# Attention loop: the second unit of key turns behind the dense products on TensorE, its copy in the next couple on ScalarE

### What is the reference?

```python
x = x + einsum('bct,bcd->bdt', x, w0[subject])          # layers 0 and 1: a 32x32 mix per sequence
x = x + einsum('bct,bcd->bdt', x, w1[condition])
# layer 2: paged attention, window of 128 keys, 8 query heads, 4 key heads of 32
q, k, v = rms_rope(x @ Wq.T), rms_rope(x @ Wk.T), x @ Wv.T
k_blocks, v_blocks = write_new_rows(k_blocks, v_blocks, k, v)
scores = einsum('bghtd,bgsd->bghts', q, k_all) * SCALE
p = softmax(where(allowed, scores, -inf))
x = x + einsum('bghts,bgsd->bghtd', p, v_all) @ Wo.T
# layer 3: a dense product and an adapter of rank 16 per sequence
x = x + x @ W.T + s_b * ((x @ A_b.T) @ B_b.T)
```

### What does the change do?

On TensorE the second unit of a couple stands behind `project` or `final` and no longer ahead of it. On ScalarE the copy of that unit is no longer the last of its couple; it stands in the next couple, behind `heads_out` and ahead of the exponentials. The amount of work is the same.

```diff
@@ ScalarE, period(o, k)
                 if not first:
                     heads_out(c - 1, 1 - par, m)
+                if k % CPG in (1, 2) and not (known and group >= GROUPS):
+                    unit_out(group, (k // CPG + 1) % 2, 2 * (k % CPG) - 1)
                 if not last:
                     exps(c + 1, 1 - par, 0)
                 if units:
                     unit_out(group, (k // CPG + 1) % 2, 2 * (k % CPG))
                 if not last:
                     exps(c + 1, 1 - par, 1)
                 probT_out(c, par)
-                if units:
-                    unit_out(group, (k // CPG + 1) % 2, 2 * (k % CPG) + 1)
@@ TensorE, period(o, k)
                 probs_T(c, par)
-                if units:
-                    unit(group, (k // CPG + 1) % 2, 2 * (k % CPG) + 1)
                 if not (known and m < 1):
                     if par == 0:
                         project(m - 1)
                     else:
                         final(m - 1)
+                if units:
+                    unit(group, (k // CPG + 1) % 2, 2 * (k % CPG) + 1)
```

### Where does the old version spend its time?

How to read it: one execution, slowest core, us unless ns; L and a number is a source line. 1 busy time by engine, 2 the same in 40 slices (tenths; PEclk the granted TensorE clock), 3 DMA queues, 4 the chain that set the end, 5 groups by cost and what they waited for, 6 DMA issues and landing times.

```text
span 520.9 us, 15812 instructions
## 1 busy us (share of the span) xinstructions
PE 377.7 (73%) x5312; PEld 300.4 (58%) x5312; DVE 342.9 (66%) x1430; ACT 252.9 (49%) x869; POOL 249.2 (48%) x507
## 2 busy tenths in 40 slices
PE   0006399955606665754877988999999999999996
PEld 0005388834405544533666776777777777777775
DVE  8909505666806657652666577777888778787782
ACT  0003145522102222222766577777777777777772
POOL 4200000000377730003585688877788887888720
PEclk9999779999867858655598899999999999999999
DMA  8887914000132256300166668888998888998600
GB/s 296 287 302 221 373 15 23 2 1 0 35 108 80 86 127 179 97 0 0 40 155 159 174 181 185 196 205 193 196 198 207 211 213 185 196 207 210 160 25 22
DMA packets 86777, 74.85 MB, mean 144 GB/s; under 512 B 33796, under 2 KB 83108, under 8 KB 84566
## 3 DMA queue, kind: packets, MB, share of 16 engines
q1 hardware_dynamic: 81046, 42.79, 32.4%
q0 software_dynamic: 5696, 31.62, 22.6%
HBM read 74.20 MB, written 28.34 MB: 197 GB/s over the span
## 4 chain that ended last, share of the span: by engine, by line
issue 36%; PE 25%; POOL 12%; DMA 10%; ACT 8%; DVE 7%; POOLq 1%; ACTq 0%; DVEq 0%
PE probT_bank L1054 8%; POOL hide L466 7%; DMA kvbuf<-in_kv,wincol 7%; ACT rope L646 4%; PE out_bank L1174 4%; PE probT_bank L1150 3%; DMA kvbuf<-new_scratch,wincol 2%; DVE early L821 2%; PE score_banks L1109 2%; PE keys_bank L1095 2%; PE out_bank L1161 2%; PE out_bank L1175 2%; PE out_bank L1168 1%; DVE ss L813 1%; ACT window L640 1%
## 5 line engine op out<-in xcount | busy, mean ns | idle before, releaser
L466 POOL TENSOR_SCALAR hide<-kpos,boundc 128x128 f32<-128x128 f32 (+1 forms) x192 | 125.0, 651 | 17.7
L646 ACT ACTIVATE rope<-rope,negm 128x176 f32<-128x176 f32 x256 | 110.4, 434 | 5.7 <-DVE negm L938 5.1
L949 DVE TENSOR_SCALAR rope<-rope,rinv 128x176 f32<-128x176 f32 x256 | 75.8, 338 | 4.5
L1054 PE MATMUL probT_bank<-wts,xres 128*128 128x256 f32 x128 | 48.1, 542 | 42.1 <-DVE early L821 40.6
L938 DVE CUSTOM_DVE_ANT_0 rope<-score_banks,hide 128x176 f32<-128x176 f32 x256 | 71.6, 334 | 10.3 <-issue 10.3
L1054 PEld LDWEIGHTS probT_bank<-wts,xres 128*128 128x128 f32 x128 | 32.4, 264 | 53.5 <-DVE early L821 45.3
L1020 PE MATMUL score_banks<-xres,work 128*128 128x256 f32 x64 | 21.1, 466 | 53.0 <-DMA work<-mix_scratch 46.2
L509 POOL MEMSET window<- 128x2048 f32 x1 | 1.8, 1805 | 113.5 <-DVE rope L767 113.5
L646 ACT ACTIVATION_READ_ACCUMULATOR rope<-rope,negm 128x1 f32 x256 | 48.6, 190 | 0.0
L1150 PE MATMUL probT_bank<-rope,window 128*32 128x64 f32 x2048 | 43.0, 224 | 5.0 <-ACT rope L655 3.8
L1020 PEld LDWEIGHTS score_banks<-xres,work 128*128 128x128 f32 x64 | 14.1, 234 | 55.6 <-issue 53.6
(11 more groups left out here) (151 smaller groups left out, 799.3 us busy)
## 6 DMA issues: line engine op xcount, KB each, us to landing
value_scratch<-kvbuf SPq DMA_DIRECT2D x16, 768.0 KB
window<-value_scratch SPq DMA_DIRECT2D x16, 512.0 KB, 10.0
xres<-in_x SPq DMA_DIRECT2D x4, 1024.0 KB, 7.7
new_scratch<-kvbuf SPq DMA_DIRECT2D x2, 2048.0 KB, 14.6
out<-early SPq DMA_DIRECT2D x32, 128.0 KB
window<-value_scratch SPq DMA_DIRECT2D x32, 96.0 KB, 8.6
new_scratch<-window SPq DMA_DIRECT2D x1, 2048.0 KB, 9.0
wts<-in_weights SPq DMA_DIRECT2D x1, 1280.0 KB, 12.9
```

The lines of the kernel that those rows point to most:

```text
L466: g.tensor_scalar(hide[:, slot, at:at + n], kpos[:, of], boundc[:, slot, k:k + 1], NEG, op, ALU.mult).then_inc(s["hide"], 1)
L646: ins = a.activation(prob[:, par, P_AT[h]:P_AT[h] + KEYS], prob[:, par, P_AT[h]:P_AT[h] + KEYS], ACT.Exp, bias=negm[:, par, h:h + 1], scal ...
L949: ins = v.tensor_scalar(prob[:, par, at], prob[:, par, at], rinv[:, par, h:h + 1], None, ALU.mult)
L1054: ins = t_.matmul(psKV[i % 2][:, 256 * (n % 2):256 * (n % 2) + 256], xres[:, n, P * c:P * c + P], wqkvT[:, c, 0:256], start=(c == 0), stop ...
```

### How fast was the old version?

| | |
|---|---|
| median of 3 runs | 524.09 us (523.93 to 528.65) |
| profiled execution, its own time | 522.76 us |
| profiled execution, span | 520.9 us |
| busy share of the span: TensorE, VectorE, ScalarE, GpSimd | 73%, 66%, 49%, 48% |
| TensorE transposes of keys (L1095) | 256, so 64 units of four |
| scores of a couple, first of a group, to the same of the next group | start at 403.21 and at 419.21 us |

### Faster or slower?

Slower: a run takes 0.57% more time than it did.

| | before | after |
|---|---|---|
| median of 20 runs | 522.82 us (519.94 to 528.65) | 525.99 us (521.07 to 528.25) |
| ratio, with its 95% interval | 1 | 1.0057 (1.0032 to 1.0081) |
| profiled execution, its own time | 522.76 us | 524.43 us |
| first to last scores of the loop in the profile | 247.08 to 505.98 us, 258.9 us | 242.78 to 507.75 us, 265.0 us |

The change costs 0.57%, 3.0 us of 522.8, with an interval of 1.7 to 4.2 us. One profile against one other is a blunt measure here: the loop of the profiled execution after started 4.3 us earlier and lasted 6.1 us longer, though nothing ahead of it had changed.

The account below looks back on a forecast made before the run. TensorE was taken to set the pace of the attention loop. Per round -0.47 - 0.20 + 0.87 + 0.33 = +0.53 us, over 15 rounds about +8 us on 524.1: 532 us, range 527.5 to 537.

Parts of the forecast that it names:

- the first couple's wait that the moved turns fill: First couple: TensorE's 0.47 us wait for ScalarE's copy of the first unit, filled by turning behind the dense products.
- the multiplication by all fifteen rounds: Attention loop: +0.53 us a round, taken for the 15 rounds with such turns, gives about +8 us on 524.1.
- The two costs: Per round: a new wait of about 0.87 us in the second couple, about 0.33 us in the third.
- The main cause of the slowdown: Second couple: first unit waits for the copy behind the heads copy, some 1.45 us after the values; about 0.87 us new.
- The late probability copy in the third couple: Third couple: moved copy stands ahead of the exponentials, delaying the probability copy, which has no slack; about 0.33 us.
- The waits that the moved turns fill: First and second couple: TensorE's waits of 0.47 and 0.20 us for the copy are filled, about 0.67 us a round.
- The other side: Copy behind the heads copy costs TensorE nothing; only 0.67 us a round is left: 514 us; faster by over 1%: 0.06.

### Why the direction was right and the size was wrong

The forecast was 532 us, 8 us more than the 524.09 us of the first three runs. Measured are 525.99 us against 522.82, 3.0 us more. A round is a group of four couples; its first two couples each turn two units of the next group's keys. Two steps failed: the size of the first couple's wait that the moved turns fill, and the multiplication by all fifteen rounds. The two costs were sized right. Another 1.3 us of the distance between 532 and 525.99 is the base, 524.09 in place of 522.82.

**The main cause of the slowdown.** In the new order ScalarE's copy of the first couple's second unit stands behind the heads copy, which waits for the values products of the second couple, and the keys bank has one buffer. So TensorE waits 0.73 to 1.1 us there before its next turns. With that one copy back at the end of its own couple, the rest of the change as it is, no such wait is left, the second couple takes 4.59 in place of 5.53 us, and the kernel took 520.35 us, beside 522.35 for the kernel before on the same chip. The forecast was 0.87 us for this; measured are 0.94 us in the length of the couple, and 1.47 us from the start of the values to the turns where 1.45 was forecast. This step held.

**The late probability copy in the third couple.** Forecast 0.33 us a round on the values that wait for it, because the copy ahead of it had no slack. Measured 0.31: the fourth couple took 4.12 us with only TensorE's order changed, 4.43 with the whole change, and the values' wait grew from 0.21 to 0.53 us. This step held too.

**The waits that the moved turns fill.** The forecast took 0.47 us for the first couple and 0.20 for the second, the idle times that the rows print. The second held: the couple took 4.76 us before, and 4.55 with only TensorE's order changed and a third of GpSimd's masks left out, where no gather holds the turns up. The first was mis-sized, and this is the largest error of the forecast: the couple fell from 4.13 to 3.42 us, 0.71, so 0.24 us a round was left out. The idle time counts from the end that the row prints for the matmul before. Two pairs of probability turns show how far off that is, the first in the kernel before:

```profile
405.12 0.38 PE L1135 MATMUL probT_bank<-ident,rope 128*128 128x128 f32 x2
```

and the same place after, where nothing waits:

```profile
404.21 0.38 PE L1135 MATMUL probT_bank<-ident,rope 128*128 128x128 f32 x2
...
404.43 1.06 PE L1161 MATMUL out_bank<-early,wts 128*128 128x128 f32 x8
```

Without a wait the next work starts 0.22 us after the start of these two, not after 0.38. The turns before the change started at 405.97, 0.85 us after 405.12, so 0.63 us were to be had and not 0.47; the remaining 0.08 us is the closer spacing of the turns and the dense products in their new order. The Trainium skill says this of the rows, in "Perfetto Trace Analysis", section "Tensor Engine Instruction (MATMUL, LD_WEIGHTS)": the profiler estimates the end of a TensorE instruction from its size and a delay, and does not observe it. The trace agrees: the printed length is 0.38 us, and the next work starts after 0.22.

With these sizes a round costs -0.71 - 0.20 + 0.94 + 0.31 = +0.34 us by the separate kernels, and +0.37 by the sum of the four couples in the traces before and after (medians of 11 rounds each, 15.95 and 16.32). The forecast was +0.53; over fifteen rounds that difference is 2 to 3 us.

**Fifteen rounds.** The forecast multiplied the cost of a steady round by all rounds that have such turns. The first four are not steady rounds: they lasted 73.7 us before and 73.9 after in the two profiles, where four steady ones take 64. There the change cost 0.2 us and not the 1.5 of four times 0.37. With a third of GpSimd's masks left out those rounds fell to 66.7 us in the kernel before, so GpSimd and its gathers have a part in their length. TensorE's clock has one too: the granted clock of the four rounds was 0.73, 0.87, 0.96 and 1.00 of full speed before, 0.65, 0.92, 1.00 and 1.00 after, and 0.74, 1.00, 1.00 and 1.00 with the lighter GpSimd, and for the same instructions of the second round TensorE was busy 17.6 us before and 15.0 with the lighter GpSimd. How much each gives is open, and 0.2 us is the difference of one profile and one other. With the lighter GpSimd the change cost 5.0 us in the same four rounds (71.8 and 66.7), 3.3 of it in the first three, so its cost there is not nil by nature. Eleven rounds at 0.37 us and 0.2 us for the first four are 4.3 us; measured are 3.0 (1.7 to 4.2). The profile of a steady stretch was carried over to rounds with another limit.

**The other side.** That the copy behind the heads copy might cost nothing, with 514 us as the outcome, did not happen, and even without the late copies 514 would not have been reached. With only TensorE's order changed the kernel took 519.71 us beside 522.35, since GpSimd issues gathers every 16.0 us and TensorE waited 7.1 us for them from 320 to 500 us. With a third of GpSimd's masks left out those waits were gone, and the same order ran 15.0 us a round and 508.37 us, beside 514.35 for the kernel before with the same lighter GpSimd.

Still open: the distance between 4.3 us and the median's 3.0, and why the rounds of the whole change from the fifth on vary from 16.0 to 17.9 us with the full GpSimd, and with the lighter one, past its fifth, only from 15.9 to 16.3. The longest has a wait of 1.8 us for the second gather. In the two profiles those eleven rounds differ by 5.9 us (176.1 and 181.9), not by 4.1.

### What carries over to other kernels?

When an evacuation of a single-buffered PSUM bank moves, ask what now stands ahead of it in its engine's list: here a copy that hangs on the products of the same couple turned a slack copy into a wait of 0.8 us. Measure a TensorE gap from start to start against the same pair without a wait, as the idle time that a row printed was a quarter too small here (0.47 us for 0.63). And before a gain per round is multiplied by the rounds, look whether they are all alike, and for the other engine that runs at nearly the same pace without waiting for TensorE: here it capped the gain of TensorE's new order.

### What did the hardware show beyond the forecast?

GpSimd, at 48% of the span, was a floor right beside TensorE at 73%. Its share says little; the distance between its gathers says it. Over the last eight rounds that was 15.9 to 16.1 us in all six kernels with the full masks, though TensorE's round was 15.4 to 16.7 us by the medians, and 15.2 us with only TensorE's order changed once a third of the masks was gone. The Trainium skill, in "Perfetto Trace Analysis", section "GPSIMD Engine Instruction", advises to time this engine's instructions by the spacing of their starts and not by the reported lengths. No run here tests the lengths; the spacing is what showed the floor.

VectorE's two normalising products (L949) took 1.05 us while GpSimd issued a gather in the kernel after, against 0.53 us elsewhere in the same couple, and a dense product 2.3 us later waited 0.24 us for VectorE:

```profile
430.60 0.53 DVE L949 TENSOR_SCALAR rope<-rope,rinv 128x176 f32<-128x176 f32 x2
...
431.50 1.08 POOL L484 DMA_INDIRECT kvbuf<-in_kv,wincol  x1 [0.54 <-PE score_banks L1109]
...
431.58 1.05 DVE L949 TENSOR_SCALAR rope<-rope,rinv 128x176 f32<-128x176 f32 x2
...
433.93 1.13 PE L1174 MATMUL out_bank<-wts,early 128*128 128x256 f32 x4 [0.24 <-DVE early L965]
```

It is not the only one. From 320 to 500 us of this trace 19 such pairs overlap in time with the issue of a gather, and nine of them took 0.72 to 1.10 us; of the 67 that do not overlap none took more than 0.66. That the gather's issue slows VectorE is argued from these times; no run took the gathers away. That the wait of 0.24 us comes from it was not followed up.
